# Last expert stage: feature-major first two layers, with each tile's expert weights copied to a fixed place

**Trace summary.** One profiled execution on the slowest core, in us unless ns is written; L12 is line 12 of the kernel. 1 busy time (PEld: TensorE's weight loads), 2 busy tenths in 40 slices (PEclk: granted clock), 3 DMA queues, 4 the chain that ended last, 5 costly groups with the idle time before them and its releaser, 6 DMA issues. The chain is left out here.

```text
span 2356.3 us, 28085 instructions
## 1 busy us (share of the span) xinstructions
PE 2026.1 (86%) x9749; PEld 1440.8 (61%) x9750; DVE 1283.5 (54%) x2469; ACT 605.7 (26%) x1133; POOL 71.3 (3%) x92
## 2 busy tenths in 40 slices
PE   1999877999858999998699999999989719999992
PEld 1487736999817877876476667666534505555551
DVE  5678876333365766766787777767533302222222
ACT  1334432111121444444232223222123101111110
POOL 1000000000000000000000000000000050000005
PEclk7999977999976999999799999999989759999996
DMA  5000004000003211212100000000060040010003
GB/s 137 13 1 0 0 28 119 25 0 0 27 0 133 66 43 38 62 36 82 59 1 1 1 1 0 0 0 1 1 250 0 3 151 25 27 31 27 27 25 112
DMA packets 64659, 91.40 MB, mean 39 GB/s; under 512 B 4806, under 2 KB 43700, under 8 KB 64316
## 3 DMA queue, kind: packets, MB, share of 16 engines
q1 hardware_dynamic: 61170, 81.96, 11.1%
q0 software_dynamic: 3072, 8.39, 1.1%
q10 hardware_dynamic: 348, 0.15, 0.0%
HBM read 73.42 MB, written 17.07 MB: 38 GB/s over the span
## 5 line engine op out<-in xcount | busy, mean ns | idle before, releaser
L1058 PE MATMUL bank<-tail_parts 128*128 128x512 f32 x2592 | 622.7, 399 | 45.9 <-DVE tail_parts L1465 17.6
L1058 PEld LDWEIGHTS bank<-tail_parts 128*128 128x128 f32 x2592 | 489.0, 192 | 157.3 <-issue 44.8
L2237 PE MATMUL bank<-arena 128*128 x780 | 301.3, 525 | 0.0
L2237 PEld LDWEIGHTS bank<-arena 128*128 128x128 f32 x780 | 139.4, 190 | 103.5 <-issue 92.9
L1049 ACT ACTIVATE tail_parts<-arena 128x512 fp32r<-128x512 f32 (+1 forms) x241 | 125.3, 554 | 178.3 <-DVE arena L1480 139.1
L1679 PE MATMUL bank<-arena 128*128 128x512 f32 x256 | 125.2, 616 | 8.6 <-DVE arena L1818 8.6
L1750 ACT ACTIVATE arena<-arena 128x512 f32<-128x512 f32 x64 | 40.5, 633 | 302.5 <-DVE arena L1828 302.5
L2341 DVE COPY arena<-bank 128x256 f32<-128x256 f32 x39 | 16.6, 424 | 183.7 <-PE bank L2277 183.7
L403 PE MATMUL bank<-arena 128*128 128x64 f32 x792 | 96.4, 280 | 6.6 <-DVE arena L429 6.6
L403 PEld LDWEIGHTS bank<-arena 128*128 128x128 f32 x792 | 93.5, 197 | 10.2 <-DVE arena L429 10.2
L1738 ACT ACTIVATE arena<-bank,arena 128x512 f32<-128x512 f32 x128 | 86.9, 682 | 49.2 <-PE bank L1058 44.5
(11 more groups left out here) (330 smaller groups left out, 2759.2 us busy)
## 6 DMA issues: line engine op xcount, KB each, us to landing
arena<-router_weights SPq DMA_DIRECT2D x32, 512.0 KB, 4.9
arena<-in_L_ffn_W_dram SPq DMA_DIRECT2D x16, 512.0 KB, 10.9
arena<-in_L_ffn_W_dram SPq DMA_DIRECT2D x8, 1024.0 KB, 13.0
arena<-in_L_cond_qkv_w_dram SPq DMA_DIRECT2D x1, 6144.0 KB, 23.2
slot_inputs<-arena SPq DMA_DIRECT2D x2, 2496.0 KB, 18.3
arena<-slot_inputs SPq DMA_DIRECT2D x39, 128.0 KB, 2.0
slot_outputs<-arena SPq DMA_DIRECT2D x39, 128.0 KB, 1.7
arena<-in_x_dram SPq DMA_DIRECT2D x2, 1024.0 KB, 10.3
```

Source lines behind the costliest of these rows:

```text
L1058: last = nc.tensor.matmul(to, w(a, k), x(b, k), start=start and k == 0 and i == 0, stop=stop and k == chunks - 1 and i == 2)
L2237: last = nc.tensor.matmul(to, inT[:, k, :], weights[:, bass.ds(e, 1), k, :].rearrange("p e n -> p (e n)"), start=False, stop=k == chunks - 1)
```

**Old kernel.**

| | before |
|---|---|
| time, median of 3 | 2356.34 us (2355.17 to 2357.64) |
| profiled execution: its time, from its first to its last instruction, is its span | 2356.3 us |
| TensorE (PE) busy | 2026.1 us, 86% |
| PE weight loads (PEld) busy | 1440.8 us, 61% |
| VectorE (DVE) busy | 1283.5 us, 54% |
| ScalarE (ACT) busy | 605.7 us, 26% |
| mean granted TensorE clock | 0.919 of full speed |

**Computes.**

```python
topv, topi = jax.lax.top_k(gate_weights, TOPK)
h = jax.nn.gelu(jnp.einsum('bsd,ndh->nbsh', x, W1) + b1[:, None, None, :], approximate=False)
h = jax.nn.gelu(jnp.einsum('nbsh,nhf->nbsf', h, W2) + b2[:, None, None, :], approximate=False)
eo = jnp.einsum('nbsf,nfd->nbsd', h, W3) + b3[:, None, None, :]
comb = jnp.sum(jax.nn.one_hot(topi, NE, dtype=x.dtype) * topv[..., None], axis=-2)
out = jnp.einsum('nbsd,bsn->bsd', eo, comb)
```

**Modification.** UP and MID swap their operands. VectorE copies the expert's W1 and W2 of a tile (128 x 1024 and 128 x 2048 float32) from the place that the register names to a fixed place, one for W1 and one for W2; 128x128 blocks of them become the stationary operand, and the activations, 128 slots wide, the moving one. The results have features on the partitions, so T1 and T2 and their copies go; the GELU is four ScalarE instructions of 128 columns with the bias as a per-partition operand (`biasB`, which the kernel already holds), and UP and MID have no bias matmul. DOWN stays as it was. In `phase_send3` only the third bias is split into parts.

```diff
-BIAS3 = 2 * H3 + D
+BIAS3 = D
...
     m.bias3 = c(E3, BIAS3, dtype=BF16, parts=3)
+    m.e3_w1_tile, m.e3_w2_tile = c(KD, H3), c(HC, H3)
...
-            for at, n, v in ((0, H3, w.L3_ffn_b1), (H3, H3, w.L3_ffn_b2), (2 * H3, D, w.L3_ffn_b3)):
-                sp.dma_start(bsrc[:, at:at + n], v).then_inc(s.ld_bias, 16)
+            sp.dma_start(bsrc, w.L3_ffn_b3).then_inc(s.ld_bias, 16)
...
-            dve.wait_ge(s.ld_bias, 48)
+            dve.wait_ge(s.ld_bias, 16)
...
-    h1, h2 = c(H3), c(H3)
-    h1T, h2T = c(HC, P), c(HC, P)
+    h1T, h2T = ([c(HC, P) for _ in range(2)] for _ in range(2))
     o = [c(D) for _ in range(2)]
-    UP, MID, T1, T2, X, DOWN = bank[0:6]
+    assert c.place[0] <= XB
+    w1, w2 = m.e3_w1_tile, m.e3_w2_tile
+    UP, MID, X, DOWN = bank[0:4]
...
-    def bias(to, e, at, n):
-
-        nc.tensor.matmul(to, m.ones16[0:3, :], m.bias3[:, bass.ds(e, 1), at:at + n].rearrange("p e n -> p (e n)"),
-                         start=True, stop=False)
-
-    def product(to, inT, weights, e, chunks):
-        for k in range(chunks):
-            last = nc.tensor.matmul(to, inT[:, k, :], weights[:, bass.ds(e, 1), k, :].rearrange("p e n -> p (e n)"),
-                                    start=False, stop=k == chunks - 1)
-        return last
...
             def body(i, p):
                 if works(i):
-                    e = expert(pe, i)
                     pe.wait_ge(s.x_out, i + 1)
-                    wait(pe, s.h1, i)
-                    bias(UP[:, :], e, 0, H3)
-                    product(UP[:, :], xT, m.e3_w1, e, KD).then_inc(s.up, 1)
-                if works(i - 2):
-                    pe.wait_ge(s.h2, i - 1)
-                    wait(pe, s.turned2_out, i - 2)
+                    pe.wait_ge(s.w1, i + 1)
+                    wait(pe, s.h1, i * HC)
                     for a in range(HC):
-                        last = nc.tensor.transpose(T2[:, a * P:(a + 1) * P], h2[:, a * P:(a + 1) * P], m.ident)
-                    last.then_inc(s.turned2, 1)
-                if works(i - 1):
-                    e = expert(pe, i - 1)
-                    pe.wait_ge(s.turned1_out, i)
-                    wait(pe, s.h2, i - 1)
-                    bias(MID[:, :], e, H3, H3)
-                    product(MID[:, :], h1T, m.e3_w2, e, HC).then_inc(s.mid, 1)
+                        for k in range(KD):
+                            last = nc.tensor.matmul(UP[:, a * P:(a + 1) * P], w1[:, k, a * P:(a + 1) * P], xT[:, k, :],
+                                                    start=k == 0, stop=k == KD - 1)
+                    last.then_inc(s.up, 1)
                 if works(i + 1):
                     turn_x(i + 1, 1 - p)
+                if works(i - 1):
+                    pe.wait_ge(s.w2, i)
+                    pe.wait_ge(s.h1, i * HC)
+                    wait(pe, s.h2, (i - 1) * HC)
+                    for a in range(HC):
+                        for k in range(HC):
+                            last = nc.tensor.matmul(MID[:, a * P:(a + 1) * P], w2[:, k, a * P:(a + 1) * P], h1T[1 - p][:, k, :],
+                                                    start=k == 0, stop=k == HC - 1)
+                    last.then_inc(s.mid, 1)
                 if works(i - 2):
                     e = expert(pe, i - 2)
-                    pe.wait_ge(s.turned2_out, i - 1)
                     wait(pe, s.out, i - 2)
-                    bias(DOWN[:, 0:D], e, 2 * H3, D)
-                    product(DOWN[:, 0:D], h2T, m.e3_w3, e, HC).then_inc(s.down, 1)
-                if works(i):
-                    pe.wait_ge(s.h1, i + 1)
-                    wait(pe, s.turned1_out, i)
-                    for a in range(HC):
-                        last = nc.tensor.transpose(T1[:, a * P:(a + 1) * P], h1[:, a * P:(a + 1) * P], m.ident)
-                    last.then_inc(s.turned1, 1)
-
-            pe.wait_ge(m.ld_e3_w1, 16 * E3)
-            pe.wait_ge(m.ld_e3_w2, 16 * E3)
+                    nc.tensor.matmul(DOWN[:, 0:D], m.ones16[0:3, :], m.bias3[:, bass.ds(e, 1), :].rearrange("p e n -> p (e n)"),
+                                     start=True, stop=False)
+                    pe.wait_ge(s.h2, (i - 1) * HC)
+                    for k in range(HC):
+                        last = nc.tensor.matmul(DOWN[:, 0:D], h2T[p][:, k, :],
+                                                m.e3_w3[:, bass.ds(e, 1), k, :].rearrange("p e n -> p (e n)"),
+                                                start=False, stop=k == HC - 1)
+                    last.then_inc(s.down, 1)
+
             pe.wait_ge(m.ld_e3_w3, 16 * E3)
             turn_x(0, 0)
             go(pe, body)
 
         @block.scalar
         def _(act):
+            def gelu(to, of, t, at, done, free, free_count, out):
+                e = expert(act, t)
+                wait(act, free, free_count)
+                act.wait_ge(done, t + 1)
+                for a in range(HC):
+                    nc.scalar.activation(to[:, a, :], of[:, a * P:(a + 1) * P], ACT.Gelu,
+                                         bias=m.biasB[:, bass.ds(e * HC + (at + a), 1)]).then_inc(out, 1)
+
             def body(i, p):
                 if works(i):
-                    act.wait_ge(s.up, i + 1)
-                    wait(act, s.turned1, i)
-                    nc.scalar.activation(h1, UP[:, :], ACT.Gelu).then_inc(s.h1, 1)
+                    gelu(h1T[p], UP, i, BIAS_B["b1"], s.up, s.mid, i - 1, s.h1)
                 if works(i - 1):
-                    act.wait_ge(s.mid, i)
-                    wait(act, s.turned2, i - 1)
-                    nc.scalar.activation(h2, MID[:, :], ACT.Gelu).then_inc(s.h2, 1)
+                    gelu(h2T[1 - p], MID, i - 1, BIAS_B["b2"], s.mid, s.down, i - 2, s.h2)
 
             go(act, body)
 
         @block.vector
         def _(dve):
             v = nc.vector
+
+            def take_w1(t):
+                e = expert(dve, t)
+                wait(dve, s.up, t)
+                v.tensor_copy(w1.rearrange("p k n -> p (k n)"),
+                              m.e3_w1[:, bass.ds(e, 1)].rearrange("p e k n -> p (e k n)")).then_inc(s.w1, 1)
+
+            def take_w2(t):
+                e = expert(dve, t)
+                wait(dve, s.mid, t)
+                v.tensor_copy(w2.rearrange("p k n -> p (k n)"),
+                              m.e3_w2[:, bass.ds(e, 1)].rearrange("p e k n -> p (e k n)")).then_inc(s.w2, 1)
 
             def take_x(t):
                 dve.wait_ge(s.x_turned, t + 1)
@@ -2341,21 +2344,19 @@
                 v.tensor_copy(xT.rearrange("p k n -> p (k n)"), X[:, 0:D]).then_inc(s.x_out, 1)
 
             def body(i, p):
-                if works(i - 2):
-                    dve.wait_ge(s.turned2, i - 1)
-                    wait(dve, s.down, i - 2)
-                    v.tensor_copy(h2T.rearrange("p k n -> p (k n)"), T2[:, :]).then_inc(s.turned2_out, 1)
                 if works(i + 1):
+                    take_w1(i + 1)
                     take_x(i + 1)
+                if works(i):
+                    take_w2(i)
                 if works(i - 2):
                     dve.wait_ge(s.down, i - 1)
                     wait(dve, stored[p], uses(i - 2, p))
                     v.tensor_copy(o[p], DOWN[:, 0:D]).then_inc(s.out, 1)
-                if works(i):
-                    dve.wait_ge(s.turned1, i + 1)
-                    wait(dve, s.mid, i)
-                    v.tensor_copy(h1T.rearrange("p k n -> p (k n)"), T1[:, :]).then_inc(s.turned1_out, 1)
-
+
+            dve.wait_ge(m.ld_e3_w1, 16 * E3)
+            dve.wait_ge(m.ld_e3_w2, 16 * E3)
+            take_w1(0)
             take_x(0)
             go(dve, body)
 
```

More of the change, by code:

```diff
@@ L2202, in phase_moe3 @@
     xT = c(KD, P)
-    h1, h2 = c(H3), c(H3)
-    h1T, h2T = c(HC, P), c(HC, P)
+    h1T, h2T = ([c(HC, P) for _ in range(2)] for _ in range(2))
     o = [c(D) for _ in range(2)]
-    UP, MID, T1, T2, X, DOWN = bank[0:6]
+    assert c.place[0] <= XB
+    w1, w2 = m.e3_w1_tile, m.e3_w2_tile
+    UP, MID, X, DOWN = bank[0:4]
     s = Names()
-    (s.x_turned, s.x_out, s.up, s.h1, s.turned1, s.turned1_out, s.mid, s.h2, s.turned2, s.turned2_out, s.down, s.out) = (
+    (s.x_turned, s.x_out, s.w1, s.w2, s.up, s.h1, s.mid, s.h2, s.down, s.out) = (
         sem("moe3_" + k) for k in (
-            "x_turned", "x_out", "up", "h1", "turned1", "turned1_out", "mid", "h2", "turned2", "turned2_out", "down", "out"))
+            "x_turned", "x_out", "w1_copied", "w2_copied", "up", "h1", "mid", "h2", "down", "out"))
     ld_x = [sem("ld_slots_even"), sem("ld_slots_odd")]
```

**Effect.** The edit saved 2.8% of the run time.

| | before | after |
|---|---|---|
| time, median | 2356.34 us (2355.17 to 2357.64) | 2289.5 us (2286.12 to 2294.66) |
| profiled execution: time, span | 2356.33, 2356.3 us | 2287.01, 2285.2 us |
| one round of the expert stage | 9.40 us | 7.71 us |
| TensorE busy | 2026.1 us | 1954.7 us |
| weight loads busy | 1440.8 us | 1523.7 us |

The ratio is 0.9718, with a 95% interval of 0.9703 to 0.9734: 66.8 us less. The four executions of after are wider apart than those of before, and they follow the mean granted clock: 2286.12 us at 0.919, 2287.01 at 0.918, 2291.99 at 0.916 and 2294.66 at 0.915.

What follows compares the result with a forecast made beforehand. The prediction took TensorE's 9.40 us expert round as the bound: 2356.3 us less 74.5 us removed plus 5 us for narrow records gave 2287 us, taken as 2286 us after small drain and register effects, range 2276 to 2306 us.

Steps and rivals of the forecast that it cites:

- TensorE is the limit: Expert stage: TensorE is busy for all of a 9.40 us round at full clock, VectorE 2.23 us, ScalarE 1.20 us.
- Transposes and biases are 1.91 us a round: Expert round: removing T1 (0.74 us), UP's bias (0.32 us) and T2 with MID's bias (0.85 us) saves 74.5 us over 39 tiles.
- 48 narrow records cost 0.12 us more than 12 wide ones: UP and MID: 5.68 us as 12 records becomes at most 5.80 us as 48, giving back 5 us in all.
- The weight loads run behind the matmuls.: UP and MID: four times the weight loads are nearly free, judged by 24 GRU-side products taking 2.90 us.
- The copies don't hold TensorE up: VectorE: copies of at most 5.3 us fit a round of some 7.6 us; W2's refill has about 3.7 us, needs 3.5 us.
- The strongest way to end slower: W2's copy, wait and semaphores exceed 6 us, TensorE waits over 2 us each round, about 2370 us; slower by over 0.2%: 0.04.
- A shorter drain of the pipeline: End of the expert stage: the shorter chain at the drain may give a little more; no separate size.
- a register read ahead of layer three: Expert register read ahead of DOWN: may cost a little, as the queue ahead holds shorter instructions; no separate size.

**Why the prediction was right, and which term was mis-sized.**

The prediction put TensorE's round at the limit, took the removed transposes and biases off it, and called the copies hidden. It said 2286 us (2276 to 2306 us); 2289.5 us was measured.

**The main cause.** Apart from the first 20 us and the last rounds of this stage TensorE is busy all the time at full clock, so the time follows the length of its round, the work for one tile. It fell from 9.40 to 7.71 us, and 39 tiles times 1.69 us are 65.9 us; the stage itself became 65.6 us shorter and the kernel 66.8 us. What was taken away is shown by itself: the kernel before with the two sets of transposes and the two bias matmuls left out, and nothing else of the change, has a round of 7.50 us and takes 2283.4 us. So removal is worth 1.90 us a round, 74 us in all, and the narrow form, with a matmul 128 columns wide for each weight load, gives 0.21 us a round back, 8 us.

**TensorE is the limit, before and after.** Right: busy for 9.40 of 9.40 us before and for 7.71 of 7.71 us after.

**Transposes and biases are 1.91 us a round.** The sum was right (1.90 us measured), its split was not, and that the sum came out so near is partly luck. The eight transposes were read as 1.27 us and the two biases as 0.64 us; with the transposes alone left out the round fell by 0.86 us, and with the biases gone too by another 1.04 us. Too much was counted for the first set of transposes, 0.21 us in which only its first weight load ran, under the matmul ahead. Too little was counted for the biases: each costs 0.52 us, since the record ahead of it and the first wide record behind it take 0.10 us longer each. The 0.21 us too much and the twice 0.10 us behind the biases, which were in no piece, cancel.

**48 narrow records cost 0.12 us more than 12 wide ones.** This is the term that was mis-sized: it is 0.21 us a round (7.71 against 7.50 us), 8 us in all where 5 us were predicted. The prediction compared lengths of groups of matmul records (5.68 against 5.80 us). A group's length holds the end of its last record, which overlaps the start of the next group: the two wide groups last 1.98 and 3.70 us, but the next group starts after 1.82 and 3.53 us. From start to start the same trace gives 0.43 us for a wide record and 0.112 us for a narrow one (24 in 2.68 us in the products beside the GRU, an earlier stage), 5.16 us against 5.36 us.

**"The weight loads run behind the matmuls."** Not in the new form: with only 64 of the 128 columns streamed, UP and MID took 5.56 us for 5.66 us, so at 128 columns the streaming hides behind something that each record costs. The loads are the likely one, busy for 7.27 of 7.71 us; no run made them narrower. It costs little only because the two are close: a record of 512 columns took 0.43 us, a quarter of that is 0.107 us, against 0.112 us. The Trainium skill, page "TensorE: Matmul & The Clock Gate", section "LDWEIGHTS (loading the stationary operand)", has a load's time go by its columns, by which 128 columns would take about 107 ns, an estimate from its formula; the trace has 112 ns a record at full clock, a little above that, and 0.21 us at half clock. The Trainium skill, same page, section "Back-to-back issue gap", says that the spacing of load and matmul pairs "is set by *both* ops"; its sustained figure of about 81 ns for 128 columns is not met by these float32 records, and the measured 112 ns decides.

**The copies don't hold TensorE up.** Right, with more room than was claimed. The bound was 5.3 us of copies a round; the two weight copies take 0.69 + 1.23 = 1.92 us. The place that W2 is copied to was said to have 3.7 us for its refill; it has 3.94 us. With a 2.29 us reduction, whose result is not used, put ahead of W2's copy the round stayed at 7.71 us, which shows it. The Trainium skill, page "VectorE: DVE Perf Modes", section "The perf-mode tier table (the rule you actually need)", gives 1227 ns for a float32 copy of 2048 elements within SBUF, and puts a reduction at the single rate, for which its tensor_tensor row has 2293 ns; the traces have 1227 ns and 2.29 us.

**The strongest way to end slower**, a W2 refill of over 6 us that stalls each round, did not come: the refill is 1.23 us. **A shorter drain of the pipeline and a register read ahead of layer three** were each left at a little. The stage's 65.6 us and the rounds' 65.9 us leave nothing of size for either.

**What to carry to other kernels.**

Where TensorE is the limit, having a layer's output come out with the features on the partitions takes away the transposes between layers and lets the bias ride on ScalarE's activation; four times as many weight loads cost 4% of the two layers here (0.21 of 5.16 us), because a float32 record of 128 columns takes 0.112 us and a quarter of one of 512 columns 0.107 us. Going from 128 to 64 moving columns saved next to nothing (0.1 us a round). Read costs on TensorE from matmul start to matmul start over a whole round, not from a load's start at one end, and look at the records on both sides of a small matmul: here a bias of 0.32 us cost 0.52 us.

**What was not expected of the hardware.**

The granted clock at the start of the stage rises at different moments in kernels that run the same order of work. In the changed kernel it is at full speed (2.4 GHz) from about 1934 us on, 6 us after the stage's first matmul; TensorE had been busy for 4.88 of those 6 us. In the one with half the moving columns TensorE was busy for 10.00 of 10.00 us in both stretches from 1940 to 1960 us and was still granted 0.50 (1.2 GHz); the rise came at about 1962 us, 33 us after its first matmul, and about 12 us of its time are put down to that. In the one with the added reduction it came at about 1945 us, 14 us after. What set it off is not shown by these runs. The mean clock of the changed kernel's four executions goes with their time (0.919 at 2286.12 us, 0.915 at 2294.66 us); whether it is this rise that moves there wasn't seen, since only one of them has a trace.

A small bf16 matmul (3 rows) between float32 matmuls cost more than its own place in the row: 0.52 us in the round for 0.32 us between its start and the next one's, as the records ahead of it and behind it each took 0.10 us longer.
